# Quantised keys and values of an attention stage: bias, rounding, maximum and final scaling placed differently

## The diff under test

The key bias is added by TensorE: each group of key matmuls begins with one of ones against a bfloat16 tile that holds the bias as three terms on three partitions. VectorE reads the keys straight from PSUM, and its scaling writes 16-bit integers, the conversion doing the rounding. The value maximum is taken over three pairs at a time in all 48 pairs and kept as a running maximum. The ranges run on without the turning of the last two pairs between them. The values' scaling is cut into eight pieces of 12 row blocks: VectorE scales six into 16-bit integers, which ScalarE converts to bfloat16, and POOL scales and rounds the other two. Each piece is stored by a DMA of its own.

```diff
 
     NPAIR = CH // 2
+    NU = NR * NPAIR
     assert NPAIR == 2 * NM
-    rows_in = lambda u: P if u < NPAIR - 1 else CR
+    rows_in = lambda t: P if t % NPAIR < NPAIR - 1 else CR
...
+    NPIECE, ON_POOL = 8, (6, 7)
+    PC = NR * CH // NPIECE
+    ORDER = (0, 1, 6, 2, 3, 4, 7, 5)
...
+        brest = sp.sb("brest", [P, 2, C])
+        bsplit = sp.sb("bsplit", [P, C], BF16)
+        ones16 = sp.sb("ones16", [P, P], BF16)
         cx = sp.sb("ctx", [P, DC, RK])
         vrow = sp.sb("vrow", [P, NR * CH, C])
         vraw = sp.sb("vraw", [P, 2, 2, C])
-        vint = sp.sb("vint", [P, 2, H1, CH, HD1], BF16)
-        kb = sp.sb("kb", [P, 2, 2 * C])
+        vi = sp.sb("vi", [P, 2, PC, C], I16)
+        vint = sp.sb("vint", [P, 4, H1, PC, HD1], BF16)
+        ki = sp.sb("ki", [P, 2, 2 * C], I16)
         kst = sp.sb("kst", [P, 2, 3, 2 * H1])
         khat = sp.sb("khat", [P, 2, 2 * C])
         ksplit = sp.sb("ksplit", [P, 2, 2, H1, 2, HD1], F16)
         kT = sp.sb("kT", [P, 2, 4, BANK], F16)
-        vabs = sp.sb("vabs", [P, NR, C])
-        vmax = sp.sb("vmax", [P, C])
+        vabs = sp.sb("vabs", [P, 2, C])
...
-            for j in range(NR):
-                sync.wait_ge(v_done, j + 1)
-                at = slice(j * CH, (j + 1) * CH)
+            for j in ORDER:
+                if j in ON_POOL:
+                    slot = 2 + ON_POOL.index(j)
+                    sync.wait_ge(vp_round, slot - 1)
+                else:
+                    slot = j % 2
+                    sync.wait_ge(v_done, j + 1)
+                at = slice(j * PC, (j + 1) * PC)
                 sync.dma_start(v_dram[:, :, at, :].rearrange("h p c d -> p h (c d)"),
-                               vint[:, j % 2].rearrange("p h c d -> p h (c d)")).then_inc(stored_v[j % 2], 16)
-            sync.wait_ge(stored, 16)
+                               vint[:, slot].rearrange("p h c d -> p h (c d)")
+                               ).then_inc(stored if j in ON_POOL else stored_v[slot], 16)
+            sync.wait_ge(stored, 16 * (1 + len(ON_POOL)))
...
+            for t in range(NU):
+                n, at = rows_in(t), t // NPAIR * CH + 2 * (t % NPAIR)
+                pool.wait_ge(v_evac, t + 1)
+                pool.tensor_tensor(vrow[0:n, at:at + 2, :], vraw[0:n, t % 2, :, :],
+                                   bias[0:n, C:2 * C].unsqueeze(1).to_broadcast([n, 2, C]), ALU.add).then_inc(v_added, 1)
+                if t:
+                    lower(t - 1)
+            lower(NU - 1)
+            pool.wait_ge(vsc_done, 1)
+            for n, j in enumerate(ON_POOL):
+                v = vrow[:, j * PC:(j + 1) * PC, :]
+                pool.tensor_tensor(v, v, vsc[:, :].unsqueeze(1).to_broadcast([P, PC, C]), ALU.mult).then_inc(vp_done, 1)
+                pool.wait_ge(vp_done, n + 1)
+                pool.tensor_scalar(vint[:, 2 + n].rearrange("p h c d -> p c h d"),
+                                   v.rearrange("p c (h d) -> p c h d", h=H1), ROUND, ROUND, ALU.add,
+                                   ALU.subtract).then_inc(vp_round, 1)
 
...
+            def turn(t):
+                n = rows_in(t)
+                pe.wait_ge(split, t + 1)
+                if t >= 2:
+                    pe.wait_ge(t_evac, t - 1)
+                for c in range(2):
+                    for q in range(4):
+                        mm = pe.transpose(tps[:, t % 2, c, q, 0:n],
+                                          ksplit[0:n, t % 2, c, 4 * q:4 * q + 4].rearrange("p h s d -> p (h s d)"),
+                                          id16[0:n, 0:n])
+                mm.then_inc(turned, 1)
+
+            for t in range(NU):
+                r, u = divmod(t, NPAIR)
+                n = rows_in(t)
+                if u % 2 == 0:
+                    pe.wait_ge(cx_in[u // 2], 16 * (r + 1))
+                if t >= 2:
+                    pe.wait_ge(k_read, t - 1)
+                for c in range(2):
+                    pe.matmul(kps[0:n, t % 2, c, :], ones16[:, 0:n], bsplit[:, :], start=True, stop=False)
+                    for k in range(DC):
+                        mm = pe.matmul(kps[0:n, t % 2, c, :], cx[:, k, keys_of(u, c)], w[:, k, 0:C],
+                                       start=False, stop=(k == DC - 1))
+                mm.then_inc(k_ready, 1)
+                if t >= 2:
+                    pe.wait_ge(v_evac, t - 1)
+                for c in range(2):
+                    for k in range(DC):
+                        mm = pe.matmul(vps[0:n, t % 2, c, :], cx[:, k, keys_of(u, c)], w[:, k, C:2 * C],
+                                       start=(k == 0), stop=(k == DC - 1))
+                mm.then_inc(v_ready, 1)
+                if u % 2 == 1:
+                    pe.nop().then_inc(cx_used, 1)
+                if t >= 2:
+                    turn(t - 2)
+            turn(NU - 2)
+            turn(NU - 1)
             pe.wait_ge(vm_ready, 1)
             for k in range(DC):
-                mm = pe.transpose(xps[:, 0, k * P:(k + 1) * P], vmax[:, k * P:(k + 1) * P], ident[:, :])
+                mm = pe.transpose(xps[:, 0, k * P:(k + 1) * P], vabs[:, 0, k * P:(k + 1) * P], ident[:, :])
             mm.then_inc(vt_ready, 1)
...
+            for t in range(NU):
+                n = rows_in(t)
+                act.wait_ge(v_ready, t + 1)
+                if t >= 2:
+                    act.wait_ge(v_added, t - 1)
+                act.copy(vraw[0:n, t % 2, :, :], vps[0:n, t % 2, :, :]).then_inc(v_evac, 1)
+                act.wait_ge(khat_done, t + 1)
+                if t >= 2:
+                    act.wait_ge(turned, t - 1)
+                act.copy(ksplit[0:n, t % 2, :, :, 0, :].rearrange("p c h d -> p (c h) d"),
+                         khat[0:n, t % 2, :].rearrange("p (g d) -> p g d", d=HD1)).then_inc(hi_done, 1)
+                if t >= 2:
+                    out_of_psum(t - 2)
+            out_of_psum(NU - 2)
+            out_of_psum(NU - 1)
+            for j in range(NPIECE - len(ON_POOL)):
+                act.wait_ge(vi_done, j + 1)
+                if j >= 2:
+                    act.wait_ge(stored_v[j % 2], 16 * (j // 2))
+                act.copy(vint[:, j % 2].rearrange("p h c d -> p c h d"),
+                         vi[:, j % 2].rearrange("p c (h d) -> p c h d", h=H1)).then_inc(v_done, 1)
 
         @block.vector
         def _(dve):
+            own = Chain(dve, own_)
+            own(dve.memset(ones16[:, :], 1.0))
+            own(dve.memset(bsplit[:, :], 0.0))
+            own(dve.memset(vabs[:, 0, :], 0.0))
             dve.wait_ge(w_in, 32)
...
+            own(dve.tensor_copy(bsplit[0:1, :], bias[0:1, 0:C]))
+            for i, p in ((1, 32), (2, 64)):
+                own(dve.tensor_copy(bsplit[p:p + 1, :], bias[p:p + 1, 0:C]))
+                own(dve.tensor_tensor(brest[p:p + 1, 0, :], bias[p:p + 1, 0:C], bsplit[p:p + 1, :], ALU.subtract))
+                own(dve.tensor_copy(bsplit[p:p + 1, :], brest[p:p + 1, 0, :]))
+                if i == 2:
+                    own(dve.tensor_tensor(brest[p:p + 1, 1, :], brest[p:p + 1, 0, :], bsplit[p:p + 1, :], ALU.subtract))
+                    own(dve.tensor_copy(bsplit[p:p + 1, :], brest[p:p + 1, 1, :]))
+            dve.nop().then_inc(b_split, 1)
+            by_head = lambda ap: ap.rearrange("p (h d) -> p h d", d=HD1)
+
+            def magnitudes(t):
+
+                j = t // 3
+                at = t // NPAIR * CH + 2 * (t % NPAIR)
+                dve.wait_ge(v_added, t + 1)
+                dve.wait_ge(v_cleared, 1)
+                own(dve.tensor_reduce(vabs[:, 1, :], vrow[:, at - 4:at + 2, :].rearrange("p c d -> p d c"), AX.X,
+                                      ALU.max, apply_absolute_value=True))
+                own(dve.tensor_tensor(vabs[:, 0, :], vabs[:, 0, :], vabs[:, 1, :], ALU.max))
+
+            for t in range(NU):
+                n, b = rows_in(t), t % 2
+                st, kh, kq = kst[0:n, b], khat[0:n, b, :], ki[0:n, b, :]
+                kp = kps[0:n, b].rearrange("p c n -> p (c n)")
+                scale = lambda i: st[:, i, :].unsqueeze(2).to_broadcast([n, 2 * H1, HD1])
+                dve.wait_ge(k_ready, t + 1)
+                own(dve.tensor_reduce(st[:, 0, :], by_head(kp), AX.X, ALU.max, apply_absolute_value=True))
+                own(dve.tensor_scalar(st[:, 1, :], st[:, 0, :], 1.0 / 127.0, 1e-8, ALU.mult, ALU.max))
+                own(dve.reciprocal(st[:, 2, :], st[:, 1, :]))
+                dve.tensor_tensor(by_head(kq), by_head(kp), scale(2), ALU.mult).then_inc(k_read, 1)
+                dve.wait_ge(k_read, t + 1)
+                if t >= 2:
+                    dve.wait_ge(split, t - 1)
+                dve.tensor_tensor(by_head(kh), by_head(kq), scale(1), ALU.mult).then_inc(khat_done, 1)
+                if t and t % 3 == 0:
+                    magnitudes(t - 1)
+            magnitudes(NU - 1)
+            dve.nop().then_inc(vm_ready, 1)
             dve.wait_ge(vt_ready, 1)
```

(118 more changed lines are left out.)

## The program it belongs to

```python
def _fq_sym(x, axis):
    s = jnp.max(jnp.abs(x), axis=axis, keepdims=True) / 127.0
    s = jnp.maximum(s, 1e-08)
    q = jnp.clip(jnp.round(x / s), -127.0, 127.0) * s
    return x + jax.lax.stop_gradient(q - x)
...
kv = (cond @ Wkv + bkv).reshape(1, -1, 2, H, hd)     # H = hd = 16
k, v = (kv[:, :, 0], kv[:, :, 1])
...
k = _fq_sym(k, axis=-1)      # a scale for each row and head
v = _fq_sym(v, axis=2)       # a scale for each column, over all rows
```

## Baseline

| what | value |
| --- | --- |
| time, median of 3 runs | 3509.71 us (3509.37 to 3516.54) |
| the profiled execution: time, span | 3518.12 us, 3516.3 us |
| busy shares of the span | PE 78%, DVE 73%, ACT 48%, POOL 45% |
| kv1: first matmul | 1516.5 us |
| kv1: DVE's first key bias add | 1522.64 us |
| kv1, 1516 to 1830 us: DVE busy | 267.9 of 314 us |
| kv1, 1516 to 1830 us: PE busy | 224.1 of 314 us |
| kv1, 1830 to 1892 us: DVE busy, granted TensorE clock | 47.5 of 62 us, 0.50 |
| each of the four value stores, issue to landing | 6.3 us |

### Its profile

How to read it: one execution, slowest core, us unless ns; L and a number is a source line. 1 busy time by engine, 2 the same in 40 slices (tenths; PEclk the granted TensorE clock), 3 DMA queues, 4 the chain that set the end, 5 groups by cost and what they waited for, 6 DMA issues and landing times. The chain is left out here.

```text
span 3516.3 us, 50746 instructions
## 1 busy us (share of the span) xinstructions
PE 2727.4 (78%) x19912; PEld 1733.2 (49%) x19912; DVE 2565.0 (73%) x3390; ACT 1687.9 (48%) x1661; POOL 1570.3 (45%) x698
## 2 busy tenths in 40 slices
PE   6899999999999947767742767767767676676597
PEld 3566666666565625756531344444444444444354
DVE  6466665666666643177896999999999999998332
ACT  2343333434333310023320788888888888888010
POOL 0123232323223220044520688888878888888000
PEclk9899999999999977988965899999899989998698
DMA  3000000000000002333213688889788878877101
GB/s 122 1 18 2 18 18 2 17 2 17 19 2 1 2 29 96 126 99 88 68 34 108 130 161 153 152 157 169 132 164 155 149 138 160 159 142 127 56 31 50
DMA packets 715356, 287.53 MB, mean 82 GB/s; under 512 B 639454, under 2 KB 696318, under 8 KB 714734
## 3 DMA queue, kind: packets, MB, share of 16 engines
q1 hardware_dynamic: 715118, 284.29, 38.5%
HBM read 101.38 MB, written 25.55 MB: 36 GB/s over the span
## 5 line engine op out<-in xcount | busy, mean ns | idle before, releaser
L1665 DVE CUSTOM_DVE_ANT_0 a_sc<-a_banks,a_sq 128x1536 f32<-128x1536 f32 (+1 forms) x800 | 1284.8, 1659 | 16.5 <-PE a_banks L1713 13.2
L1599 POOL TENSOR_SCALAR a_pt<-a_pp 128x3072 bf16<-128x3072 uint8 x400 | 1092.3, 2751 | 240.8 <-DMA a_pp<-a_pi 224.4
L1612 ACT ACTIVATE a_pi<-a_sc,a_nb 128x2888 uint8<-128x2888 f32 x400 | 1076.4, 2693 | 240.9 <-DVE a_nb L1633 240.9
L1713 PE MATMUL a_banks<-a_kb,a_qb 128*128 128x512 f16 (+1 forms) x2304 | 633.9, 386 | 361.6 <-DVE a_mx L1665 347.3
L311 POOL TENSOR_TENSOR a_big<-a_big 128x2400 f32<-128x2400 f32 x32 | 168.5, 5264 | 920.4 <-ACT a_big L671 920.4
L1750 PEld LDWEIGHTS a_banks<-a_vb,a_pt 128*128 128x128 bf16 (+1 forms) x9216 | 367.5, 97 | 219.3 <-POOL a_pt L1599 48.3
L1713 PEld LDWEIGHTS a_banks<-a_kb,a_qb 128*128 128x128 f16 x2304 | 166.7, 99 | 544.0 <-DVE a_mx L1665 422.8
L1750 PE MATMUL a_banks<-a_vb,a_pt 128*128 128x16 bf16 (+1 forms) x9216 | 381.6, 171 | 32.2 <-POOL a_pt L1599 32.1
L396 PE MATMUL a_banks<-a_QT,a_KT 128*128 128x400 f32 (+1 forms) x768 | 281.3, 517 | 2.0 <-ACT a_V L658 2.0
L410 PE MATMUL a_banks<-a_big,a_V 128*128 128x400 f32 (+1 forms) x768 | 271.0, 505 | 0.0
L533 DVE SCALAR_TENSOR_TENSOR a_big<-a_banks,a_krs,a_mt 128x400 f32<-128x400 f32 (+1 forms) x384 | 241.3, 633 | 33.4 <-PE a_banks L396 21.7
(11 more groups left out here) (227 smaller groups left out, 3325.6 us busy)
## 6 DMA issues: line engine op xcount, KB each, us to landing
a_cx<-in_ctxT SPq DMA_DIRECT2D x8, 1444.0 KB, 5.9
a_kb<-k_split SPq DMA_DIRECT2D x16, 722.0 KB, 4.6
a_kl<-k_split SPq DMA_DIRECT2D x16, 722.0 KB, 6.6
kv_ctx<-in_ctxT SPq DMA_DIRECT2D x20, 512.0 KB, 4.5
k_split<-kv_kT SPq DMA_DIRECT2D x80, 128.0 KB, 2.4
m_wi<-in_wi SPq DMA_DIRECT2D x8, 1024.0 KB, 8.4
m_wo<-in_wo SPq DMA_DIRECT2D x8, 1024.0 KB, 10.8
a_pp<-a_pi SPq DMA_TRANSPOSE x400, 3.8
```

Source lines behind the costliest of these rows:

```text
L1599: pool.tensor_scalar(pt[:, g], pp[:, g].bitcast(U8).rearrange("p b (q s) -> p b s q", s=2), 1.0, 0.0, ALU.mult, ALU.add).then_inc(conv_don ...
L1612: act.activation(pi[:, g, 0:RK], sc[:, (NR * t + g) % NPAIR, :], ACT.Exp, bias=nb[:, t % 2:t % 2 + 1], scale=1.0, accum_out=sums[:, j % 3, ...
L1665: dve.tensor_tensor_reduce(sc[:, (NR * t + g) % NPAIR, UAT[s]:UAT[s] + w], flat[:, s * 3 * BANK:s * 3 * BANK + w], sq[:, column[t]:column[ ...
L1713: mm = pe.matmul(psum[:, b, 0:w], qb[:, par, g, qt * P:(qt + 1) * P], kb[:, par, at:at + w], start=True, stop=True)
```

## Forecast, written ahead of the run

VectorE was taken to bound the stage; at 4.6 us a pair the loop gives 301 - 221 - 2 = 78 us, the tail 9.6 + 10 = 20, together 98, so 3510 - 98 = 3412 us, range 3383 to 3440.

## Measured

The edit saved 2.6% of the run time.

The changed kernel takes 3423.16 us (3422.57 to 3426.38, 4 runs) against 3513.12 us for the kernel before in the same comparison: a ratio of 0.9743, 95% interval 0.9722 to 0.9763, so 90 us less. The forecast was 3412 us, range 3383 to 3440.

A forecast was written before the change was run, and what follows sets the result against it.

The forecast's parts named there:

- VectorE bounds the loop, and the two removed instructions come off the path: Key loop: VectorE never idles while TensorE waits 1.02 us a pair; bias add 0.68 us and rounding pass 1.09 go.
- 4.6 us a pair, from 4.4 us for each engine and 0.2 because the two would not mesh: Key loop: VectorE and TensorE each need about 4.4 us, imperfectly meshed; 221 us for 48 pairs, a gain of 78.
- 2 us for splitting the bias ahead of the loop: Ahead of the loop: it starts later behind the splitting of the bias, so 2 us come off the gain.
- A shorter maximum behind the loop: Between last pair and values' scaling: 16.6 us become 7, a short maximum and the same small chain; gain 9.6 us.
- 37 us for scaling and storing the values, with a quarter of them on POOL: Tail: VectorE's six pieces about 20 us, POOL's two about as long, slowing each other; 47.0 us become 37, gain 10.
- Eight stores of short lines slower than four of long ones: Tail: eight stores of shorter lines are unlikely to go as fast as four long ones; counted within the 37 us.
- The total: Whole kernel: loop 78 us and tail 20 together save 98 us, 3510 to 3412; chance of a time below 0.97.
- the pair of 5.2 us: Key loop: slow end of the 4.2 to 5.2 us a pair that the range allows.
- the scaling of 46 us: Tail: slow end of the 27 to 46 us for the values' scaling that the range allows.
- The way to a slower kernel: POOL locks out VectorE's PSUM conversions and small operations: pair 6.3 us, short-line stores stretch the tail to 64, about 3512 us.

## Looking back

### Why the prediction was right in its total and wrong in its tail

The main cause of the gain is that VectorE has less to do for each pair of row blocks, in a loop in which it was the pacing engine. With the key bias and the rounding pass both put back on VectorE, the kernel took 3499.6 us instead of 3423.2: 76 of the 90 us were gone, and the loop was 79.1 us longer. Letting the ranges run on is the second cause: with the stops between them put back alone, the stage was 22.5 us longer. Point by point:

- **VectorE bounds the loop, and the two removed instructions come off the path: right.** The whole loop fell from 300.3 to 205.5 us. The forecast took 0.68 us a pair for the bias add and 1.09 for the rounding pass, and counted both as work. Of the rounding pass only 0.43 us are work; the rest is time in which POOL held it, and such time moves to other instructions. The bias alone put back cost 48.1 us of loop where its own instructions are 32.8 us; the rounding alone cost 43.5 where its own are 23.2. Most of the rest appeared in other instructions with two SBUF inputs, which met POOL more often (the product that multiplies the scale back went from 939 to 1297 and 1326 ns). Together the two cost 79.1, less than the sum.
- **4.6 us a pair, from 4.4 us for each engine and 0.2 because the two would not mesh: mis-sized.** It came to 4.28 (205.5 / 48). The 0.2 was about right; the 4.4 was too large for both. TensorE runs from turning to turning in 4.12 us with the two bias matmuls in it, each of which starts only 0.11 us ahead of the float32 ones, and VectorE is busy 4.0 us a pair. With two buffers between them the engines run nearly level (198 and 192 of 206 us busy). So the loop gave 94.8 us where 78 were forecast.
- **2 us for splitting the bias ahead of the loop: right in size, but hidden.** The stretch ahead of VectorE's first keys stayed at 13.5 us after 13.6. With the bias back on VectorE and the splitting left out it was 11.0 and 11.5 us, so the splitting costs 2 to 2.5 us against the changed kernel. What met it is that TensorE now hands over a pair's keys ahead of its values: VectorE starts 3.7 us behind the first key matmul, where before it waited 6.1 us, for the pair's last value matmul.
- **A shorter maximum behind the loop: right.** Forecast 9.6 us, measured 8.2 (17.6 to 9.4).
- **37 us for scaling and storing the values, with a quarter of them on POOL: the step that failed.** It took 59.5 us, more than the 47.0 before and outside the 27 to 46 that the range was to allow. The prediction said that VectorE and POOL "slow each other" but priced the two as parallel, each with 20 us of work. With POOL idle, VectorE's piece takes 3.35 us; next to POOL's instructions it took 9.8 and 11.1. With all eight pieces on VectorE and ScalarE the tail took 37.0 us and the kernel 3405.0 us; that this is the forecast's 37 is chance, for the forecast was of a tail with POOL's share in it. With VectorE held until POOL was done, the tail rose only from 59.5 to 64.3 us. The two engines had been taking turns, and of the two, POOL is the slower: its quarter of the values costs 34.4 us alone, the whole on VectorE 26.4.
- **Eight stores of short lines slower than four of long ones: right in rate, but not what lengthened the tail.** They ran at 261 GB/s against 327, and the same eight stand in the tail of 37.0 us.
- **The total:** 98 us forecast, 90 measured. By luck two errors nearly cancelled: the loop gave 17 us more than forecast, and the tail took 22.5 us longer; the maximum gave 1.4 less. Another 3 us between 3412 and 3423 are the kernel before, which took 3513.1 us in the comparison and 3509.7 in the runs that the forecast started from. The range's lower end, 3383 us, is both of its extremes added up, but its upper end, 3440, is about what the pair of 5.2 us makes alone; with the scaling of 46 us it would be 3450.
- **The way to a slower kernel,** VectorE's reads of PSUM and its small operations locked out by POOL, had the right mechanism, mostly in the wrong place. VectorE's scaling from PSUM was never slowed (682 to 693 ns in all 48 pairs). Of the small operations one was held, the 32-element product with 1/127: 0.36 us on average against 0.18 when POOL was idle, 9 us in the loop. The 3512 us forecast for this case leave out the 2 us for the splitting. The long waits struck the values' scaling, where both operands lie in SBUF.

The Trainium skill's page "SBUF — State Buffer", section "SBUF: two separate sides", states that the port pair that VectorE and GpSimd share is "an **exclusive lock**, not a bandwidth split": whichever starts first keeps it for its whole instruction, a GpSimd instruction or a VectorE one that runs in a 2-port mode or has two SBUF inputs (the latter only against a GpSimd instruction that reads SBUF). Beside POOL's multiplications the trace agrees: a VectorE piece that began under one ended 3.2 us behind it, nearly its full 3.35. Beside POOL's rounding it agrees only in part: a piece ended 0.6 us behind the recorded end of the rounding (1755.01 against 1754.39), so some 2.7 of its 3.35 us lay inside that record. Here the measurement decides: one after the other the two engines took 54.2 us for the values and side by side 48.1, so 6.1 us overlapped. Whether the rounding lets go of the port early or its recorded end is late stays open.

What else is open: the maximum in steps was not tried by itself. For VectorE it is more work in the loop, fifteen steps of together 42.9 + 6.4 us in place of three long passes of 31.9 us, and what it gives back behind the loop is 8.2 us. The handing over of keys ahead of values was not tried by itself either. With bias and rounding both back on VectorE the loop was still 15.7 us shorter than before: VectorE was idle 28 us less in it (11.2 against 39.5 us) and busy 12.5 us more. The 28 us are near the 22.5 that the stops between ranges cost when put back, but how much of them is the handing over is not shown. The 12.5 us are 25.3 more for the maximum (42.6 + 14.6 against 31.9), less some 15 by which POOL held the rounding pass and the 32-element product for a shorter time (53.0 to 48.4 and 20.9 to 10.4), and 2 more for the scaling.

### What to carry to other kernels

Before giving POOL a share of VectorE's work, look whether VectorE's instruction reads two SBUF tensors while POOL works: here the two shares then nearly added up instead of running side by side, and the slower engine's share cost its own full time. Compare the durations of one VectorE instruction with POOL idle and with POOL at work, for two with a single SBUF input grew as well (the rounding pass from 0.43 to 1.38 us). Take work off the engine that paces a loop, but forecast it by the loop's next bound (here TensorE's 4.12 us a pair) and by what its unchanged instructions will wait for in the new rhythm, not by the removed instruction's duration. Loops over ranges should keep their pipeline filled across the boundary: three stops cost 22.5 us here.

### What the runs showed of the hardware that was not expected

- A POOL rounding of 3072 float32 elements into bfloat16, written in another order, took 10.55 us alone, longer than the multiplication of two float32 tensors of that size, 6.65 us. The page of before has a POOL conversion of 3072 uint8 elements at 2.75 us.
- VectorE instructions with one SBUF input differ. In the loop before, the rounding pass took 0.43 us in the 7 pairs in which POOL was idle and 1.22 on average in the 41 others, and the 32-element product with 1/127 took 0.18 and 1.00; the maximum over SBUF (686 ns), the reciprocal (352 ns) and the bias add out of PSUM (682 ns) took the same beside POOL and without it.
- A VectorE product with two SBUF inputs made POOL wait in its turn: the first multiplication of POOL took 9.83 us beside VectorE's first piece and 6.65 alone.
- Scaling float32 from PSUM to 16-bit integers took VectorE 691 ns for 512 elements, the same as to float32 in the kernel with the rounding back (691 ns), so the rounding by conversion is free.
- Stores in lines of 384 bytes reached 261 GB/s while they ran, those in lines of 768 bytes 327 GB/s before. The traffic of both follows in 40 slices each, first the tail without POOL (1734 to 1771 us), then the tail of the kernel before (1845 to 1888 us):

```profile
GB/s 0 0 0 0 0 0 0 87 261 261 241 213 262 261 115 114 262 261 214 238 261 261 90 136 262 262 195 257 261 261 67 166 261 261 188 265 261 261 38 0
```

```profile
GB/s 0 0 0 0 0 1 314 325 328 326 169 0 0 0 0 263 328 325 327 220 0 0 0 0 208 326 326 326 277 0 0 0 0 149 327 325 326 322 14 0
```
